# First feed-forward layer: x rows normed one tile further ahead, GELU tables loaded early, a quarter of the centring on GpSimd

## The diff under test

Four parts. (1) x tiles are normed, rounded, transposed and copied one tile further ahead: VectorE norms tiles 0 to 3 at the start, and round 1 transposes tiles 2 and 3 (`X_IN`); the small buffers `inv_parts` and `inv_row` grow from 2 to 4 slots. In the middle rounds `norm_x` moves from the end of VectorE's round to between `centre` and `mean`. (2) GpSimd gets columns 0 to 511 of `centre` as two operations (add of the negative mean, product with gamma), VectorE keeps columns 512 to 2047 in its one fused operation; `normed` waits for both. (3) ScalarE does a one-column Gelu at the start of the first feed-forward, so that the table is loaded there. (4) It does the same with the tanh Gelu at the start of the last feed-forward.

```diff
@@ last_feed_forward, ScalarE
+                    act.activation(table[:, :], negm[:, :], ACT.Gelu_apprx_tanh)
                     ln_scalar_copy(act, use, LN_BANKS, xq, integers=True, tiles=[0])
@@ biased_feed_forward
+                RING = 4
+                X_IN = {0: (1,), 1: (2, 3), 2: (4,), 3: (5,), 4: (6,), 5: (7,)}
...
-                inv_parts = sb(name + "_inv_parts", [P, 2, RB], stack=stack)
-                inv_row = sb(name + "_inv_row", [RB, 2, P], F32R, stack=stack)
+                inv_parts = sb(name + "_inv_parts", [P, RING, RB], stack=stack)
+                inv_row = sb(name + "_inv_row", [RB, RING, P], F32R, stack=stack)
...
+                POOL_COLS, DVE_COLS = slice(0, F // 4), slice(F // 4, F)
...
                 turn_order = [("x", 0), ("row", 0)]
                 for i in ROUNDS:
-                    if i + 1 < NT:
-                        turn_order += [("x", i + 1), ("row", i + 1)]
+                    for t in X_IN.get(i, ()):
+                        turn_order += [("x", t), ("row", t)]
                     if tile_in(i - 2):
                         turn_order += [("h", 4 * (i - 2) + f) for f in range(4)]
@@ GpSimd
+                    def centre(t):
+                        if t == 0:
+                            pool.wait_ge(affine_in, 32)
+                        pool.wait_ge(square_done, t + 1)
+                        rows = hid[:, t, POOL_COLS]
+                        pool.tensor_scalar(rows, rows, nmean[:, t:t + 1], None, ALU.add).then_inc(var_done, 1)
+                        pool.wait_ge(var_done, 2 * t + 2)
+                        pool.tensor_tensor(rows, rows, gamma[:, POOL_COLS], ALU.mult).then_inc(root_done, 1)
...
                         if tile_in(i - 1):
                             hidden_root(i - 1)
+                            centre(i - 1)
                         if tile_in(i - 3):
                             ln_root(pool, use + 1, i - 3)
@@ TensorE
                         if tile_in(i):
                             up(i)
-                        if i + 1 < NT:
-                            turn_x(i + 1)
+                        for t in X_IN.get(i, ()):
+                            turn_x(t)
@@ ScalarE
                     act.wait_ge(parts_clear, 2)
+                    act.activation(squares[:, 0:1], magic[:, :], ACT.Gelu)
                     round_x(0)
                     copy_x(0)
                     round_x(1)
                     for i in ROUNDS:
                         if tile_in(i):
                             gelu(i)
-                        if i + 1 < NT:
-                            copy_x(i + 1)
+                        for t in X_IN.get(i, ()):
+                            copy_x(t)
...
                         if tile_in(i - 1):
                             round_hidden(i - 1)
-                        if i + 2 < NT:
-                            round_x(i + 2)
+                        for t in X_IN.get(i + 1, ()):
+                            round_x(t)
@@ VectorE
                         dve.wait_ge(square_done, t + 1)
-                        c.step(dve.scalar_tensor_tensor(hid[:, t, :], hid[:, t, :], nmean[:, t:t + 1], gamma[:, :],
-                                                        ALU.add, ALU.mult))
+                        c.step(dve.scalar_tensor_tensor(hid[:, t, DVE_COLS], hid[:, t, DVE_COLS], nmean[:, t:t + 1],
+                                                        gamma[:, DVE_COLS], ALU.add, ALU.mult))
...
-                        dve.wait_ge(root_done, t + 1)
+                        dve.wait_ge(root_done, 2 * t + 2)
...
                     norm_x(0)
                     norm_x(1)
+                    norm_x(2)
+                    norm_x(3)
                     for i in ROUNDS:
-                        if i < 2:
-                            norm_x(i + 2)
+                        if i == 1:
+                            norm_x(4)
                         if tile_in(i - 3):
                             residual(i - 3)
                         if tile_in(i - 1):
                             centre(i - 1)
+                        if 2 <= i <= 4:
+                            norm_x(i + 3)
                         if tile_in(i):
                             mean(i)
                         if tile_in(i - 1):
                             normed(i - 1)
-                        if 2 <= i and i + 2 < NT:
-                            norm_x(i + 2)
```

More of the change, by code:

```diff
@@ L2066, in last_feed_forward @@
                 ident_b = sb(name + "_ident_b", [P, P], BF16, stack=stack)
+                table = sb(name + "_table", [P, 1], stack=stack)
                 ident_set = sem(name + "_ident_set")
@@ L2312, in hidden_root @@
                                            ).then_inc(var_done, 1)
-                        pool.wait_ge(var_done, t + 1)
+                        pool.wait_ge(var_done, 2 * t + 1)
                         pool.tensor_tensor(root[:, one], hvar[:, one], minus_half[:, :], ALU.pow
@@ L2334, in turn_x @@
                         wait_turn_bank(pe, "row", t)
-                        pe.transpose(PS[0:RB, turn_bank("row", t), 0:P], inv_parts[:, t % 2, :], ident[:, :]
+                        pe.transpose(PS[0:RB, turn_bank("row", t), 0:P], inv_parts[:, t % RING, :], ident[:, :]
                                      ).then_inc(row_done, 1)
@@ L2355, in up @@
                                         pe.wait_ge(b1_low, 1)
-                                last = pe.matmul(bank, inv_row[:, t % 2, :], b1_parts[:, at:at + 512],
+                                last = pe.matmul(bank, inv_row[:, t % RING, :], b1_parts[:, at:at + 512],
                                                  start=False, stop=True)
@@ L2424, in copy_x @@
                         act.wait_ge(row_done, t + 1)
-                        if t >= 2:
-                            act.wait_ge(up_done, 2 * t - 2)
-                        act.activation(inv_row[:, t % 2, :], PS[0:RB, turn_bank("row", t), 0:P], ACT.Copy
+                        if t >= RING:
+                            act.wait_ge(up_done, 2 * (t - RING + 1))
+                        act.activation(inv_row[:, t % RING, :], PS[0:RB, turn_bank("row", t), 0:P], ACT.Copy
                                        ).then_inc(row_copied, 1)
@@ L2495, in norm_x @@
                         dve.wait_ge(ln_turn, n - AHEAD + 1)
-                        if t >= 2:
-                            dve.wait_ge(row_done, t - 1)
+                        if t >= RING:
+                            dve.wait_ge(row_done, t - RING + 1)
                         dve.wait_ge(ln_rooted, n + 1)
@@ L2506, in norm_x @@
                             dve.wait_ge(parts_clear, 2)
-                        high = inv_parts[:, t % 2, 0:RB:RB - 1]
+                        high = inv_parts[:, t % RING, 0:RB:RB - 1]
                         c.step(dve.tensor_scalar(xmax[:, one], xmax[:, one], EPS, None, ALU.max))
@@ L2519, in norm_x @@
                         c.join()
-                        dve.tensor_tensor(inv_parts[:, t % 2, 32:33], inv_deq[:, one], inv_parts[:, t % 2, 0:1],
+                        dve.tensor_tensor(inv_parts[:, t % RING, 32:33], inv_deq[:, one], inv_parts[:, t % RING, 0:1],
                                           ALU.subtract).then_inc(x_scaled, 1)
```

## The computation

```python
def _L0_ffn_ref(x, w1, b1, gamma, beta, w2, b2):     # D = 512, F = 2048
    def activation_quant(x):
        scale = 127.0 / jnp.clip(jnp.max(jnp.abs(x), axis=-1, keepdims=True), EPS, None)
        return jnp.clip(jnp.round(x * scale), -128.0, 127.0) / scale
...
    def bitlinear(x, w, b):
        return jnp.einsum('bsd,fd->bsf', activation_quant(x), weight_quant(w)) + b
...
    h = bitlinear(x, w1, b1)
    h = jax.nn.gelu(h, approximate=False)
    h = layernorm(h, gamma, beta)
    return bitlinear(h, w2, b2)

x = x + _L0_ffn_ref(_layernorm(x, axis=-1), ...)
```

## Baseline

| | before |
|---|---|
| median of 3 runs | 1244.78 us (1243.7 to 1248.16) |
| profiled execution, its own time | 1246.42 us |
| its span in the profile | 1244.6 us |
| busy over the span: PE, DVE, ACT, POOL | 92%, 66%, 53%, 40% |
| first feed-forward, first to last GELU start (L2433) | 678.2 to 756.4 us |
| GpSimd add or product of 128x512 f32 (L642) | mean 1308 ns |

### Profiler output for the unedited kernel

How to read it: one execution, slowest core, us unless ns; L and a number is a source line. 1 busy time by engine, 2 the same in 40 slices (tenths; PEclk the granted TensorE clock), 3 DMA queues, 4 the chain that set the end, 5 groups by cost and what they waited for, 6 DMA issues and landing times. The chain is left out here.

```text
span 1244.6 us, 17325 instructions
## 1 busy us (share of the span) xinstructions
PE 1149.1 (92%) x6319; PEld 820.1 (66%) x6319; DVE 816.9 (66%) x1418; ACT 660.3 (53%) x1229; POOL 494.8 (40%) x519
## 2 busy tenths in 40 slices
PE   6899999979999999989977799788899999899998
PEld 5566666657777668878765455656678875588644
DVE  5566667748888655633586798467675545757696
ACT  2555655547777641236354797346365546721363
POOL 0677777855555001144342354433255553111000
PEclk9999999979999999999999899899999999999999
DMA  3443444333000034330124100010211103026201
GB/s 126 131 125 112 119 131 125 93 122 103 26 27 18 1 136 149 122 119 1 35 86 159 53 1 1 1 35 2 69 43 45 50 1 136 1 102 220 85 1 68
DMA packets 40290, 92.65 MB, mean 74 GB/s; under 512 B 3853, under 2 KB 18509, under 8 KB 37197
## 3 DMA queue, kind: packets, MB, share of 16 engines
q1 hardware_dynamic: 40206, 91.55, 22.0%
HBM read 83.14 MB, written 8.39 MB: 74 GB/s over the span
## 5 line engine op out<-in xcount | busy, mean ns | idle before, releaser
L642 POOL TENSOR_TENSOR roped<-roped,turned 128x512 f32<-128x512 f32 x92 | 118.4, 1308 | 62.4 <-DVE turned L570 57.7
L183 POOL TENSOR_SCALAR veps<-meanvar 128x1 f32<-128x1 f32 (+1 forms) x42 | 28.6, 680 | 266.0 <-DVE meanvar L178 265.3
L796 ACT ACTIVATE probs<-PS,nmax 128x257 f32<-128x257 f32 x128 | 59.0, 474 | 30.6 <-DVE nmax L837 30.6
L570 DVE TENSOR_TENSOR roped<-PS,rope_q_sb 128x512 f32<-128x512 f32 x96 | 65.2, 681 | 11.5 <-PE PS L146 11.1
L744 PE MATMUL PS<-kT,BIG 128*128 128x257 f32 x256 | 64.1, 395 | 0.5 <-ACT kT L814 0.5
L144 PE MATMUL PS<-wa_HT,wa_wqk 128*128 128x512 f32 x160 | 62.5, 391 | 2.1 <-DVE wa_HT_low L236 1.6
L1796 POOL TENSOR_TENSOR BIG<-BIG,wa_turned 128x512 f32<-128x512 f32 x32 | 46.6, 1457 | 39.7 <-DVE wa_turned L1818 39.7
L146 PE MATMUL PS<-wa_HT,wa_wqk_low 128*128 128x512 f32 x160 | 62.3, 389 | 0.0
L145 PE MATMUL PS<-wa_HT_low,wa_wqk 128*128 128x512 f32 x160 | 62.3, 389 | 0.0
L845 DVE TENSOR_SCALAR probs<-probs,rinv 128x257 f32<-128x257 f32 x128 | 60.2, 531 | 1.1
L769 PE MATMUL PS<-pT,kr 128*128 128x512 f32 x128 | 60.7, 597 | 0.0
(11 more groups left out here) (303 smaller groups left out, 3358.1 us busy)
## 6 DMA issues: line engine op xcount, KB each, us to landing
piece<-in_ffw SPq DMA_DIRECT2D x32, 512.0 KB, 3.8
wo<-in_ffw SPq DMA_DIRECT2D x8, 1024.0 KB, 6.6
wa_wo<-in_ffw SPq DMA_DIRECT2D x8, 1024.0 KB, 5.0
f_w<-ternary SPq DMA_DIRECT2D x3, 2048.0 KB, 8.5
wa_raw<-in_wqk SPq DMA_DIRECT2D x20, 256.0 KB, 2.7
wq_raw<-in_wq SPq DMA_DIRECT2D x16, 256.0 KB, 4.2
kv<-in_ctx SPq DMA_DIRECT2D x32, 128.0 KB, 2.2
wo<-in_wo SPq DMA_DIRECT2D x1, 4096.0 KB, 17.8
```

The costliest lines, as they stand in the source:

```text
L570: return dve.tensor_tensor(by_position(dst[:, m, half(j)]), by_position(src), table(k, m), ALU.mult)
L642: return pool.tensor_tensor(kept, kept, turned[:, m, half(j)], ALU.add)
L796: act.activation(probs[:, b % 2, g, 0:L], PS[:, g, 0:L], ACT.Exp, bias=nmax[:, b % 2, g:g + 1], accum_out=rsum[:, b % 2, g:g + 1]).then_in ...
```

## On the chip

Change in run time: +0.28%.

The changed kernel is slower by a little: 1249.51 us against 1245.73 us (medians of 19 runs each), ratio 1.0028 with a 95% interval of 1.0016 to 1.004, that is some 3.5 us (2.0 to 5.0).

What follows compares the result with a forecast made beforehand. The prediction took TensorE to bind the middle rounds and VectorE the drain. Terms of +0.4, +0.2 and -0.6 us summed to about zero, giving 1244.5 us, between 1240.5 and 1247.5, with chance 0.81 for the same.

Steps and rivals of the forecast that it cites:

- +0.4 us in the fill: Before tile 0's `normed`: GpSimd's two operations, perhaps 2 us, come partly behind VectorE's centring, 0.4 us more.
- +0.2 us for a larger buffer: Clearing the larger buffer costs perhaps 0.2 us.
- -0.6 us in the drain: VectorE binds in the drain, ScalarE waiting 2.00 us for the last tile's scale; up to 0.59 us comes back.
- nothing in the middle rounds: TensorE binds, 11.28 us a round; order of banks and copies is kept, so less VectorE work leaves them as they are.
- nothing for the early tables: The early table buys nothing: the first GELU, table loaded, still waited 0.31 us for TensorE.
- the wait stays: Fill: TensorE's 3.17 us idle before tile 3's transposes stays, as tile 4 takes the same place behind `round_hidden(0)` on ScalarE.
- The strongest way named to another end: Earlier `norm_x` removes the fill's 3.17 us idle and slower matmuls; shorter VectorE rounds drain faster: some 7 us, 1238 us; faster 0.13.

## Afterwards

### Why the prediction was wrong

The prediction was 1244.5 us, about no change, with 1247.5 us as its upper bound; measured were 1249.51 us and a ratio of 1.0028 (1.0016 to 1.004). About 1 us of the distance lies in the kernel before, which had 1244.78 us in three runs and 1245.73 us in 19. The prediction added small terms to about zero: +0.4 us in the fill, +0.2 us for a larger buffer, -0.6 us in the drain, nothing in the middle rounds and nothing for the early tables. GpSimd's part of the centring made three of them wrong: it cost 1.22 us in the fill, 1.42 us in the middle rounds and 1.09 us in the drain.

**The main cause: GpSimd's quarter of the centring.** With that alone undone the kernel ran at 1.0001 of the time before (0.9984 to 1.0018), and the first feed-forward, from its first transposes of x to those of the next stage, fell from 112.91 to 109.18 us (110.42 us before). A second pair, without the early table of the last feed-forward in both, had 113.46 us with GpSimd's centring and 109.77 us without, and medians of 1245.92 and 1243.59 us. Of the 3.73 us, 1.22 us had come by the start of `up(3)`, 1.42 us more by `up(7)` and 1.09 us in the drain (1.21, 1.41 and 1.07 us in the second pair).

Put alone into the kernel before, the same quarter cost 1.59 us (112.01 us): 1.20 us by `up(3)`, nothing in the middle rounds and 0.69 us in the drain. So more than half of the loss needs the new order of the x tiles as well. Without GpSimd's part that order was a gain, 1.24 us in the first pair, and 3.73 - 1.24 = 2.49 us is the loss of this stage. The early table of the last feed-forward adds 0.24 to 2.11 us to it; together 2.7 to 4.6 us, where the times have 2.0 to 5.0 us.

- **The fill, put at +0.4 us.** The mechanism was foreseen: GpSimd's operations come partly behind VectorE's, and the first `normed` waits for them. Its size was not. GpSimd's two operations were put at about 2 us, though two at the page's 1.3 us are 2.6 us already, and took 1.58 us (adding one scalar a row) and 1.27 us (product), 2.93 us with the gap. `normed` waited 1.35 us, and then GpSimd's addition of b2 got ahead of it and stretched it from 2.34 to 3.28 us. TensorE's idle went from 3.02 us, with VectorE centring all, to 5.42 us: 2.4 us and not 0.4. Of that 1.22 us was left at `up(3)`: TensorE's mean granted clock between the idle and `up(3)` was 0.72, against 0.65 with VectorE centring all.
- **The addition's hold, not in the sum.** In these traces the two engines take turns by whole operations: with the addition moved away, `normed` took 2.35 us. The Trainium skill, SBUF — State Buffer, section "SBUF: two separate sides", states such an exclusive lock between a VectorE operation with two SBUF inputs or in a two-port mode and a GpSimd operation (against two inputs only one that reads SBUF): whichever starts first holds it, and the other is blocked in full. The traces agree: 3.28 against 2.35 us. What the hold costs the stage is open: with the addition moved away it took 112.95 us, and two profiles with the addition in its place took 112.91 and 113.46 us. So the hold is shown as a mechanism and not as a price.
- **The middle rounds, "left as they are".** TensorE's own work was the limit before, with 0.89 us idle in a round of 11.28 us. The prediction saw that banks and copies keep their order, but did not weigh that the norm of x moves to right behind `centre` on VectorE, nor that VectorE could become the limit. In the changed kernel GpSimd's product held the norm of x (1.50 us, not 0.55) or was itself held (2.88 us, not 1.27). ScalarE waited 1.57 us for VectorE's scale, TensorE 1.56 us for ScalarE's copy behind it, and one round took 12.29 us. With VectorE centring all, the same round took 65.71 - 54.37 = 11.34 us. With GpSimd's centring in the old order, where the norms took 0.55 us, it took 66.97 - 55.68 = 11.29 us, so this loss needs both parts of the change. That it is the new place of the norm, and not another part of the new order, was not run apart.
- **The drain, put at up to -0.6 us.** VectorE did bind there, and its part of the centring did take 0.53 us less. But the last `normed` then waited 1.24 us for GpSimd, whose product had been held by VectorE's centring (2.90 us), and ScalarE's wait for the scale grew from 2.00 to 2.67 us. With an eighth of the columns on GpSimd this wait was gone and the stretch was 110.09 us.
- **Tiles one further ahead, "the wait stays".** Right for the fill's idle: 3.02 us against 3.17. But the order was a gain later on, which the prediction did not count: without GpSimd's centring the stretch was 109.18 and 109.77 us in two kernels, 0.65 to 1.24 us below before. In the round from `up(6)` to `up(7)` the x transposes are gone (76.07 - 65.71 = 10.36 us against 11.60 us), and they stand in the second round, ahead of the idle. The times do not resolve so small a gain.
- **Early tables, "buy nothing".** Right for the first feed-forward, where the first GELU waits for TensorE with or without it. The last one was not weighed, and there it costs. The load stands ahead of the copies of x, and the weights of TensorE's first product are loaded 0.46 us later. The Trainium skill, ScalarE: Activation LUTs, section "What ACT_TABLE_LOAD costs", gives 1283 ns for the load, and the trace agrees with 1.28 us. The stage took 70.83 or 70.84 us in the four kernels without that early load, and 71.07, 71.12, 71.16 and 72.94 us in the four with it. The last, the profile of the changed kernel, holds a longer spell at the lower clock (0.58 mean against 0.72 before). What it costs in the median run is open between 0.24 and 2.11 us; taking it out moved the ratio from 1.0028 to 1.002 and, with VectorE centring all, from 1.0001 to 0.999, both within their intervals.
- **The larger buffer to clear, put at 0.2 us:** the first transposes came 3.52 us after the first norm, not 3.42: 0.1 us.

The strongest way named to another end was a gain of 7 us by the earlier norm; nothing of that size came: with VectorE centring all, the fill's idle was still 3.02 us.

### What to carry to other kernels

Before columns go from VectorE to GpSimd, look in the trace for GpSimd operations that are long only while VectorE works; if there are any, the two will take turns, and what counts is when the slower share ends and what GpSimd issues next. Centring a quarter saved VectorE 0.53 us a tile and cost the stage 1.6 us in the old order and 3.7 us in the new one, so two changes that meet in one engine's round have to be priced together. Before a table load is moved, look whether the first activation waits for the table: in both feed-forwards it waited for TensorE, and ahead of the copy that feeds TensorE the load delayed the start by 0.46 us.

### What the runs showed of the hardware that was not expected

- GpSimd's operation with one tensor input (a scalar per row added) is slower than its product of two: 1.58 against 1.27 us at 512 columns, 0.94 against 0.72 us at 256.
- The hold goes both ways, and a norm of 512 columns on VectorE with one tensor input is held too: 1.50 us in place of 0.55.
- Equal idles on TensorE did not give equal stages: after an idle of 5.42 and 5.41 us `up(3)` came at 33.02 and 33.62 us, after 4.48 and 4.47 us at 33.08 and 32.64 us. The mean granted clock between the idle and `up(3)` was 0.72, 0.67, 0.64 and 0.68.
- Around the table load no further pause is seen on ScalarE: in the changed kernel the load starts at 1170.99 us, takes 1.28 us, and the next activation starts at 1172.29 us.
